# Graph layers on batch pairs: normalisations in three steps over three slots, attention prepared in three slots

## What was changed

The stages of a normalisation become three functions (centre, variance, scale) that stand in three successive slots, with square and root of ScalarE in the second and the third, and with two sets of the small sums in turn. The preparation of the attention becomes three functions in slots 0, 1 and 2; its matmul of the destination scores contracts over the 64 rows of its own batch, no longer over 128. The attention's tiles start in slot 5, and the last of their steps and the normalisation of their pair run into the next period, since the loop now runs over slots. One of the two 512-column halves of each turned tile is copied out of PSUM by ScalarE, except for the last pair, where VectorE takes both. The loop of GpSimd keeps its work.

```diff
 def late_layers(nc, k, x_cur, out, embedding, weight, bias, value, W1, b1, W2, b2, W, a):
 
-    PERIODS, SLOTS = PAIRS + 2, 22
-    PRODUCTS, PASSING = 6, 6
+    SLOTS = 22
+    PRODUCTS, PASSING, TILES_FROM = 6, 6, 5
...
+    def edge_step(slot):
+        e, j = divmod(slot - 2 * SLOTS - TILES_FROM + 3, SLOTS)
+        return (e, j - 3) if 0 <= e < PAIRS else (None, 0)
+
+    norm_from = {n - 1: (0, n) for n in range(1, PAIRS)}
+    norm_from.update({SLOTS * p + SLOTS - 1: (1, p) for p in range(PAIRS)})
+    norm_from.update({SLOTS * (p + 1) + PASSING + 4 * STEPS - 1: (2, p) for p in range(PAIRS)})
+    norm_from.update({SLOTS * (U // 2 + 2) + TILES_FROM + 10 + U % 2 * NT: (3, U) for U in range(B)})
+    END = max(norm_from) + 3
+
+    def starting(slot, kind):
+        found, n = norm_from.get(slot, (None, 0))
+        return n if found == kind else None
...
-        total, var, std = (sb(name, [P, 2 * NT]) for name in ("total", "var", "std"))
+        total, var, std = (sb(name, [P, 2, 2 * NT]) for name in ("total", "var", "std"))
...
-            def prepare(e):
+            def turn_edge_x(e):
                 pe.wait_ge(normed[2], e + 1)
                 for half in range(2):
                     bank, full = thin_bank("x4", e, half)
                     for t in range(TPH):
                         last = pe.transpose(bank[:, at(0, t, P)], x_tile(e, half * TPH + t), k["ident"][:, :])
                     last.then_inc(full, 1)
+
+            def edge_values(e):
                 for half in range(2):
                     thin_taken(pe, "x4", e, half)
                     bank, full = thin_bank("nat", e, half)
...
                         last = pe.matmul(bank[:, at(0, t, P)], x_pairs[:, at(0, half * TPH + t, P)], w2[:, :],
                                          start=True, stop=True)
                     last.then_inc(full, 1)
+
+            def edge_scores(e):
                 if e == 0:
                     pe.wait_ge(edge_w_in, 1)
                 bank, full = thin_bank("src", e)
                 for t in range(NT):
                     last = pe.matmul(bank[:, at(0, t, 2)], x_pairs[:, at(0, t, P)], wa[:, 0:2], start=True, stop=True)
                 last.then_inc(full, 1)
-                for b in range(2):
-                    banks, full = wide_bank("dst", 2 * e + b)
-                    for half in range(2):
-                        last = pe.matmul(banks[:, half, :], dst_w[:, b, :], x_pairs[:, at(0, half, HALF)], start=True, stop=True)
-                    last.then_inc(full, 1)
+                places = [wide_bank("dst", 2 * e + b) for b in range(2)]
+                for half in range(2):
+                    for b, (banks, full) in enumerate(places):
+                        last = pe.matmul(banks[:, half, :], dst_w[at(0, b, C), b, :], x_pairs[at(0, b, C), at(0, half, HALF)],
+                                         start=True, stop=True)
+                        if half == 1:
+                            last.then_inc(full, 1)
...
+            for slot in range(END):
+                period, s = divmod(slot, SLOTS)
+                c, m, prepared = cheb_pair(period), passing_pair(period), edge_pair(period)
+                (e, j), part = edge_step(slot), s - PASSING
...
+                if prepared is not None and s == 0:
+                    turn_edge_x(prepared)
+                if prepared is not None and s == 1:
+                    edge_values(prepared)
+                if prepared is not None and s == 2:
+                    edge_scores(prepared)
+                if e is not None and 0 <= j < TILES:
+                    turn_tile(TILES * e + j)
...
-            def norm(kind, n):
-                X, (sums, variance, root), squares = norm_places(kind, n)
-                wide_of = list(sums.shape) + [C]
+            def rows_of(sums):
+                shape = list(sums.shape) + [C]
+                return sums.unsqueeze(len(shape) - 1).broadcast_to(shape)
+
+            def centre(kind, n):
                 i = norm_at[kind, n] = len(norm_at)
+                X, (sums, _, _), _ = norm_places(kind, n, i)
+                if kind == 1:
+                    wide_taken(dve, "y", n, 2 * NT - 1)
                 dve.tensor_reduce(sums, X, AX.X, ALU.add).then_inc(summed, 1)
                 dve.wait_ge(summed, i + 1)
-                dve.scalar_tensor_tensor(out=X, in0=sums.unsqueeze(len(wide_of) - 1).broadcast_to(wide_of), scalar=-1.0 / C,
-                                         in1=X, op0=ALU.mult, op1=ALU.add).then_inc(centred, 1)
+                dve.scalar_tensor_tensor(out=X, in0=rows_of(sums), scalar=-1.0 / C, in1=X,
+                                         op0=ALU.mult, op1=ALU.add).then_inc(centred, 1)
+
+            def variance(kind, n):
+                i = norm_at[kind, n]
+                _, (_, place, _), squares = norm_places(kind, n, i)
                 dve.wait_ge(squared, i + 1)
-                dve.tensor_reduce(variance, squares, AX.X, ALU.add).then_inc(varied, 1)
+                dve.tensor_reduce(place, squares, AX.X, ALU.add).then_inc(varied, 1)
                 dve.wait_ge(varied, 2 * i + 1)
-                dve.tensor_scalar(variance, variance, 1.0 / C, EPS, ALU.mult, ALU.add).then_inc(varied, 1)
+                dve.tensor_scalar(place, place, 1.0 / C, EPS, ALU.mult, ALU.add).then_inc(varied, 1)
+
+            def scale(kind, n):
+                i = norm_at[kind, n]
+                X, (_, _, root), _ = norm_places(kind, n, i)
                 dve.wait_ge(rooted, i + 1)
                 dve.reciprocal(root, root).then_inc(inverted, 1)
                 dve.wait_ge(inverted, i + 1)
-                dve.tensor_tensor(X, X, root.unsqueeze(len(wide_of) - 1).broadcast_to(wide_of), ALU.mult).then_inc(normed[kind], 1)
+                dve.tensor_tensor(X, X, rows_of(root), ALU.mult).then_inc(normed[kind], 1)
...
-            def take_tile(T):
+            def take_tile(T, g):
                 Q = T // 2
-                for g in range(2):
-                    bank, free = thin_filled(dve, "tile", T, g)
-                    if T % 2 == 0 and Q >= 2:
-                        thin_filled(dve, "mix", Q - 2)
-                    dve.tensor_copy(quarter_row(Q, g)[:, :, at(0, T % 2, P)],
-                                    bank.rearrange("p (t n) -> p t n", t=TPH)).then_inc(free, 1)
+                bank, free = thin_filled(dve, "tile", T, g)
+                if T % 2 == 0 and Q >= 2:
+                    thin_filled(dve, "mix", Q - 2)
+                dve.tensor_copy(quarter_row(Q, g)[:, :, at(0, T % 2, P)],
+                                bank.rearrange("p (t n) -> p t n", t=TPH)).then_inc(free, 1)
...
+            centre(0, 0)
+            variance(0, 0)
+            scale(0, 0)
+            for slot in range(END):
+                period, s = divmod(slot, SLOTS)
+                c, m, prepared = cheb_pair(period), passing_pair(period), edge_pair(period)
+                (e, j), part = edge_step(slot), s - PASSING
...
+                if e is not None and 0 <= j < TILES:
+                    take_tile(TILES * e + j, 0)
+                    if e == PAIRS - 1:
+                        take_tile(TILES * e + j, 1)
+                if m is not None and 0 <= part < 4 * STEPS and part % 4 == 3:
+                    take_news(m, part // 4)
+                if c is not None and s == 3:
+                    take_first(c)
+                if c is not None and s in (4, 5):
+                    take_second(c, s - 4)
+                if e is not None and 0 <= j + 2 < TILES:
+                    maximum(TILES * e + j + 2)
+                if e is not None and 3 <= j <= TILES + 1 and j % 2 == 1:
+                    take_back(QUARTERS * e + j // 2 - 1)
+                if slot - 2 in norm_from:
+                    scale(*norm_from[slot - 2])
+                if slot - 1 in norm_from:
+                    variance(*norm_from[slot - 1])
+                if c is not None and s >= PRODUCTS:
+                    accumulate(c, s - PRODUCTS)
+                if starting(slot, 3) is not None:
+                    finish(starting(slot, 3))
+                if slot in norm_from:
+                    centre(*norm_from[slot])
...
-            def norm(kind, n):
-                X, (_, variance, root), squares = norm_places(kind, n)
+            def square(kind, n):
                 i = norm_at[kind, n]
+                X, _, squares = norm_places(kind, n, i)
                 act.wait_ge(centred, i + 1)
                 act.activation(squares, X, ACT.Square).then_inc(squared, 1)
+
+            def root(kind, n):
+                i = norm_at[kind, n]
+                _, (_, variance, place), _ = norm_places(kind, n, i)
                 act.wait_ge(varied, 2 * i + 2)
-                act.activation(root, variance, ACT.Sqrt).then_inc(rooted, 1)
+                act.activation(place, variance, ACT.Sqrt).then_inc(rooted, 1)
...
-            def take_prepared(e):
+            def take_edge_x(e):
```

(221 more changed lines are left out.)

27 lines of the change are left out of this document (removed).

## What the kernel has to compute

```python
x = _layernorm(x + L0(x, adj, Wh, bh, W_out, b_out))     # 8 attention heads, then an output attention
x = _layernorm(x + L1(x, adj, embedding, weight, bias))  # Chebyshev: orders 1, A, 2AA-1, weights per node
x = _layernorm(x + L2(x, adj, value, W1, b1, W2, b2, 0)) # message passing, 3 steps: v = W2 relu(W1 [v, adj v])
x = _layernorm(x + L3(x, adj, W, a))                     # additive graph attention

def L3(input, adj, W, a):
    h = input @ W
    e = leaky_relu(h @ a[:64] [:, :, None] + h @ a[64:] [:, None, :], 0.2)
    attention = softmax(where(adj > 0.5, e, -9e15), axis=2)
    return elu(attention @ h)
```

## Where the time went without the edit

| what | before |
|---|---|
| median of 3 runs | 2794.88 us (2793.12 to 2795.23) |
| profiled execution: its time, its span | 2796.37 us, 2794.6 us |
| TensorE matmuls busy | 2606.4 us (93%) |
| VectorE busy | 2131.0 us (76%) |
| ScalarE busy | 1711.8 us (61%) |
| GpSimd busy | 1413.3 us (51%) |

### One profiled run, no edit

The page is one execution under the profiler, slowest core; times in us unless marked ns, Lnnn a source line. Parts: engine busy times, 40 slices in busy tenths (PEclk is TensorE's granted clock), DMA queues, the critical chain, the costliest instruction groups (busy, mean ns, idle before and its releaser), DMA issues. The chain is left out here.

```text
span 2794.6 us, 37638 instructions
## 1 busy us (share of the span) xinstructions
PE 2606.4 (93%) x13467; PEld 1345.2 (48%) x13467; DVE 2131.0 (76%) x3268; ACT 1711.8 (61%) x3059; POOL 1413.3 (51%) x382
## 2 busy tenths in 40 slices
PE   7999999999999999999999999999997986986865
PEld 4554555455555455555555555454443443443544
DVE  7899898889889888998898888866544455456437
ACT  5777777777777777777777777752012332332546
POOL 5777677677677767777677777654000000000000
PEclk9999999999999999999999999999997997997978
DMA  3000000000000000000000000001000000000000
GB/s 106 12 9 13 9 9 12 12 9 9 12 8 11 11 9 12 9 12 12 12 9 12 12 12 9 9 8 20 0 1 0 1 4 4 0 1 8 1 8 8
DMA packets 106636, 30.48 MB, mean 11 GB/s; under 512 B 96150, under 2 KB 97238, under 8 KB 106454
## 3 DMA queue, kind: packets, MB, share of 16 engines
q1 hardware_dynamic: 106454, 28.08, 4.9%
HBM read 25.70 MB, written 2.36 MB: 10 GB/s over the span
## 5 line engine op out<-in xcount | busy, mean ns | idle before, releaser
L591 POOL TENSOR_SCALAR st_floor_l<-st_tiles 128x1024 bf16<-128x1024 f32 x288 | 1305.5, 4533 | 525.9 <-DVE st_tiles L409 525.9
L504 ACT ACTIVATE st_weights_t<-st_turn 128x512 f32<-128x512 f32 x1152 | 624.2, 598 | 424.9 <-PE st_turn L318 424.8
L409 DVE TENSOR_TENSOR st_tiles<-st_S,graph 128x1024 f32<-128x1024 f32 x576 | 703.0, 1221 | 166.8 <-PE st_S L309 164.7
L497 ACT ACTIVATE st_tiles<-st_tiles,st_neg_max 128x1024 f32<-128x1024 f32 x576 | 666.4, 1157 | 12.2 <-DVE st_neg_max L422 11.8
L318 PEld LDWEIGHTS st_turn<-ident,st_tiles 128*128 128x128 f32 x4608 | 492.7, 141 | 258.3 <-issue 129.6
L318 PE MATMUL st_turn<-ident,st_tiles 128*128 128x128 f32 x4608 | 579.3, 278 | 5.7 <-ACT st_tiles L497 4.6
L309 PE MATMUL st_S<-st_x_t,st_q 64*128 64x512 f32 x2048 | 511.6, 617 | 1.9 <-ACT st_q L510 1.2
L332 PE MATMUL st_mix<-st_weights_t,x_cur 128*64 128x512 f32 x2048 | 495.9, 605 | 0.0
L422 DVE CUSTOM_DVE_ANT_0 st_tiles<-st_tiles,st_floor_e 128x1024 f32<-128x1024 f32 x288 | 352.5, 1224 | 7.6
L422 DVE CUSTOM_DVE_ANT_0 st_tiles<-st_tiles,st_floor_l 128x1024 f32<-128x1024 f32 x288 | 350.9, 1218 | 0.0
L1058 DVE SCALAR_TENSOR_TENSOR x_cur<-la_wide,la_emb,x_cur 128x128 f32<-128x128 f32 x512 | 178.8, 350 | 164.8 <-PE la_wide L849 148.6
(11 more groups left out here) (166 smaller groups left out, 2316.5 us busy)
## 6 DMA issues: line engine op xcount, KB each, us to landing
st_scale<-st_scratch SPq DMA_DIRECT2D x128, 128.0 KB, 3.3
graph<-in_adj SPq DMA_DIRECT2D x8, 512.0 KB, 8.4
x_cur<-in_x SPq DMA_DIRECT2D x8, 256.0 KB, 5.0
out<-x_cur SPq DMA_DIRECT2D x8, 256.0 KB, 2.6
la_w<-in_L_gnn_weight SPq DMA_DIRECT2D x6, 256.0 KB, 5.9
st_scratch<-st_row_inv SPq DMA_DIRECT2D x64, 4.0 KB
st_head_w<-in_L_gnn_Wh SPq DMA_DIRECT2D x2, 256.0 KB, 3.8
st_out_w<-in_L_gnn_W_out SPq DMA_DIRECT2D x1, 256.0 KB, 10.8
```

The lines of the kernel that those rows point to most:

```text
L409: dve.tensor_tensor(tiles[:, t % RING, :], S[:, slot, :], k["graph"][:, i, :], ALU.mult).then_inc(taken[slot], 1)
L497: act.activation(tiles[:, t % RING, :], tiles[:, t % RING, :], ACT.Exp, bias=neg_max[:, u % 4, i:i + 1], scale=-1.0, accum_out=row_sum[:, ...
L504: act.activation(weights_t[:, u % 2, g * TPH:(g + 1) * TPH, at(0, i, P)], bank.rearrange("p (t n) -> p t n", t=TPH), ACT.Copy).then_inc(fr ...
L591: pool.tensor_scalar(floor_l[:, p % 2, :], tiles[:, late(p) % RING, :], 0.0, NEG_HEADS, ALU.is_equal, ALU.mult).then_inc(floor_l_in, 1)
```

## Forecast, written ahead of the run

TensorE was taken to bound the second half when fed, with waits at period starts and in mid-period. 2795 - 82 (waits) - 14 (preparation) + 4 (later tiles, extra slots) gave about 2703 us, with clock won back 2698 us, range 2662 to 2728.

## Measured

The kernel now needs 2.8% less time.

| | before | after |
|---|---|---|
| median | 2794.0 us (4 runs, 2792.32 to 2795.23) | 2716.06 us (4 runs, 2715.27 to 2718.06) |
| ratio | | 0.9723, 95% interval 0.9706 to 0.9739 |
| span of the profiled execution | 2794.6 us | 2713.5 us |
| TensorE matmuls busy, mean granted clock | 2606.4 us, 0.966 | 2582.7 us, 0.981 |

The change gains 77.9 us; the profiled spans differ by 81.1 us. TensorE carries out the same 13467 matmuls in 23.7 us less busy time; the rest of the difference is idle time that went away.

What follows compares the result with a forecast made beforehand.

Steps and rivals of the forecast that it cites:

- The place of the gain: TensorE's waits at each attention period's start and in mid-period, 127.1 us, to be reduced by splitting each normalisation over three slots.
- The term of the waits: Second half of the kernel: 127.1 us of TensorE waits less about 45 us that stays, so 82 us saved.
- The gain from a TensorE that is fed: Attention preparation after gaps: 3 to 4 us less at each of four starts, 14 us; some clock also won in mixing.
- The cost of the last slots: Later tiles and extra slots at the kernel's end: perhaps 4 us added.
- the two smaller terms: Faster preparation, 14 us, with clock won back in the mixing; and 4 us added for later tiles and extra slots.
- The way in which it could have become slower: ScalarE's in-order queue: extra copies, about 30 us, hold back exponentials in every slot, nothing won at period starts; about 2815 us, chance 0.03.

## Review

### Why the prediction was right in direction and size, and what it mis-sized

The forecast was 2698 us, between 2662 and 2728; 2716.06 us were measured. The main cause of the gain of 77.9 us is the split of the normalisations. In one piece they made ScalarE and VectorE stand for each other at the head of their queues, with the copies and exponentials that TensorE needed behind them. With each normalisation back in one piece and all else of the change kept, the kernel took 2750.53 us: 34.5 us were lost, more than with any other part put back by itself. Put back into slot 0, the preparation lost 20.5 us; halved rows and ScalarE's tile copies are worth 2.8 and 1.7 us, if anything. The rest was not had from a single edit. The split without the other parts took 2729.35 us, 65.1 us better than before, but that kernel holds one thing more: the attention's second normalisation had also moved from the end of its period into the next one, behind the preparation. What that move is worth by itself was not run.

**The place of the gain was right, its reason at a period's start only in part.** The forecast put it in TensorE's waits at the start of each attention period and in mid-period, and took both for the work of the split. In mid-period that held: with the normalisations put back in one piece, waits of 6.87 and 6.70 us stood in the period looked at, where the change has 3.73 and under 2 us. At a period's start the first products of the preparation waited up to 17.7 us before, while ScalarE stood 11.42 and 5.02 us in two normalisations; after the change such a wait is 5.5 to 5.9 us. But with the normalisations in one piece it was 7.20 us at the second pair's start, so the split brings only 1.7 us there. Read from the trace, most of the other 10.5 us went because the attention's second normalisation no longer stands there; before, it held ScalarE's queue for 9.5 us ahead of the copies. The forecast did not name this.

**The term of the waits was too large.** The forecast took 82 us off TensorE's idle time: 127.1 us in three groups of waits (first products of the preparation, first transposes after a gap, mixing), less 45 us that would stay. The three groups did fall by 72.9 us, to 54.2 us. But three waits grew or came new: the step after the mixing waits 14.8 us for tile copies of VectorE (7.0 us before), and other matmuls wait 5.6 and 5.5 us where such waits were not. Over all groups from 2080 us on, the waits went from 145.9 to 91.0 us, a fall of 54.9 us. So of the 27.1 us by which the term is too large, 9.2 us stayed in the three groups beyond the 45, 5.5 us are the old wait at a period's start before another matmul, and 12.4 us are the net of other waits. The forecast counted what the change takes away and not what would then come last. Part of the new wait is a whole attention output on VectorE. After the change VectorE shows in its timeline:

```profile
2264.13 0.68 DVE L1147 SCALAR_TENSOR_TENSOR la_elu<-la_attended,la_elu 128x512 f32<-128x512 f32 x1
2264.85 0.69 DVE L1151 SCALAR_TENSOR_TENSOR x_cur<-la_elu,x_cur 128x512 f32<-128x512 f32 x1
2265.57 0.69 DVE L1027 TENSOR_REDUCE la_total<-x_cur 128x8 f32<-128x512 f32 x1
2266.29 0.69 DVE L1029 SCALAR_TENSOR_TENSOR x_cur<-la_total,x_cur 128x512 f32<-128x512 f32 x1
2266.90 0.68 DVE L1131 COPY graph<-la_thin 128x512 f32<-128x512 f32 x1
```

The tile copy (L1131) stands behind the attention's output and the centring, which are still one block of four instructions, and TensorE waits 3.73 us for it. In the kernel with the split and none of the other parts that block stands one slot earlier, and no wait of this length for such a copy appears at that place. That the slot is the reason was not tried by itself, so this part of the explanation is read from the traces and not shown. At a period's start the prepared copies still stand behind one square, which waits 8.00 us for VectorE; the forecast let such waits stay only in the last period and at the head of the one before. Moving the copies ahead of the square was not tried.

**The gain from a TensorE that is fed was somewhat too small.** The forecast gave 14 us for the preparation and about 5 us elsewhere. TensorE's busy time fell by 23.7 us, 21.6 us of it in the preparation (products 15.1 to 13.3, source scores 13.6 to 8.9, destination scores 24.8 to 9.7 us). The granted clock over the span rose from 0.966 to 0.981. Not all of this is time gained: 7.9 us of it come from the halved rows, and with 128 rows again the kernel took 2718.83 us, 2.8 us more, within the spread of the runs.

**The cost of the last slots does not show.** 4 us were set for later tiles and extra slots. From the first message-passing matmul of the fourth pair to the end, the trace gives 195.6 us before and 182.3 us after; a cost inside that fall was not measured apart. So the miss of 18 us is the 27.1 us of the waits, less up to 9 us by which the two smaller terms were too pessimistic; that these partly made up for it was luck.

**The way in which it could have become slower did not happen.** ScalarE's 48 extra half-tile copies were the risk. With VectorE taking them all again the kernel took 2717.71 us, no different, and a steady round of message passing takes 39.3 to 39.6 us in either. That the copies do not bound is what the forecast held.

**Not foreseen: the two large parts do not add.** The split without the spread preparation brings 65.1 us, the spread preparation (with tiles that run into the next period, normalisations in one piece) 39.4 us, together only 77.9. Both kernels with one part also have the attention's second normalisation moved off the period's start, and at the second pair's start both have the wait of 17.67 us down, to 6.34 us with the split and to 7.21 us with the spread; that can only be had once. At the third pair's start it is otherwise: the spread cuts the wait from 17.69 to 7.59 us with the one before the first tile unchanged at 5.89 us, while the split without the spread has 6.34 us and then 15.38 us before the first tile, hardly less in sum. So this wait explains some of the overlap of 26.6 us, and the rest stays open.

### What to carry to other kernels

A short chain that goes back and forth between two engines costs little by itself; it costs what stands behind it in both queues, so put its steps into successive slots and let other work stand between them, or move the chain behind the work that is waited for. When a wait is to be taken away, ask what ends second there: the old total of a group of waits bounds the idle time that its removal can save, and here 54.9 us of net fall came from groups of 127.1 us. Two repairs of the same wait do not add. A run of each part alone shows that, if nothing else moves with it: here the place of a normalisation moved in both, and the runs cannot say what that place is worth.

### What the runs showed of the hardware

A wait costs again behind itself. The stretches around the 3.73 us wait after the change (from and to; length, busy us and instructions of PE, PEld, DVE, ACT, POOL; then PEclk, DMA share, GB/s), and below them the same twelve products before and behind the wait:

```profile
2256.00:2264.00 8.00, 8.00 (x46) 3.48 (x44) 2.60 (x8) 5.48 (x9) 0.00 (x0) 1.00 0.00 0
2264.00:2268.70 4.70, 0.97 (x4) 0.93 (x4) 4.60 (x9) 1.68 (x4) 0.00 (x0) 0.86 0.01 2
2268.70:2274.20 5.50, 5.50 (x14) 1.90 (x13) 1.16 (x6) 2.27 (x4) 0.00 (x0) 0.50 0.00 0
```

```profile
2258.26 2.85 PE L863 MATMUL la_wide<-la_w,la_order 64*128 64x512 f32 x12
...
2268.74 5.49 PE L863 MATMUL la_wide<-la_w,la_order 64*128 64x512 f32 x12
```

The granted clock is full before the gap and 0.50, the lower level of 1.2 GHz, after it. The twelve products take 5.49 us behind the wait against 2.85 us ahead of it, so the 3.73 us wait costs 2.64 us more; behind the same wait one period later they take 5.42 us.

Two sets of 64 rows run at once: with TensorE fed, eight destination matmuls of 512 columns take 1.99 us with 64 rows, alternating between the upper and the lower half of the rows, and 3.68 us with 128 rows. The Trainium skill, page "TensorE: Matmul & The Clock Gate", Part 3 (Packing small matmuls), says that matmuls on separate row groups run concurrently in the array; the trace agrees, with 1.85 times for two groups.

A switch of ScalarE's function costs little more than its load: in the kernel before, a load starts at 2341.49 us, takes 1.28 us, and the exponential after it starts at 2342.78 us. The Trainium skill, page "ScalarE: Activation LUTs", section "What ACT_TABLE_LOAD costs", gives about 1283 ns for the load and about 1380 ns of draining beside it; the trace agrees on the load and shows no drain of that length here, and the measurement decides.
